# A fused stack of four graph layers: VectorE's work ahead of each message loop in another order

**Trace summary.** How to read it: one execution, slowest core, us unless ns; L and a number is a source line. 1 busy time by engine, 2 the same in 40 slices (tenths; PEclk the granted TensorE clock), 3 DMA queues, 4 the chain that set the end, 5 groups by cost and what they waited for, 6 DMA issues and landing times.

```text
span 4714.0 us, 89945 instructions
## 1 busy us (share of the span) xinstructions
PE 3386.3 (72%) x19852; PEld 2679.0 (57%) x19853; DVE 2636.6 (56%) x8701; ACT 1385.5 (29%) x3324; POOL 2742.4 (58%) x2814
## 2 busy tenths in 40 slices
PE   6986664888881877677776867777678866663877
PEld 3665553777761776455554744555476544443775
DVE  6333334566630356877774467777643366666364
ACT  2321110000010422333334733333275344443411
POOL 0147777777766730567775737777573377773720
PEclk9998886555565889888887988888798655555997
DMA  9224433222230994677777747777773212125983
GB/s 294 79 94 132 133 128 92 51 53 53 53 25 4 392 290 120 176 184 188 185 188 143 198 114 188 185 182 191 142 196 88 105 50 52 51 51 84 400 258 88
DMA packets 666452, 669.48 MB, mean 142 GB/s; under 512 B 117649, under 2 KB 542970, under 8 KB 666249
## 3 DMA queue, kind: packets, MB, share of 16 engines
q0 software_dynamic: 134688, 357.94, 28.1%
q1 hardware_dynamic: 531690, 310.62, 24.2%
HBM read 434.62 MB, written 233.72 MB: 142 GB/s over the span
## 4 chain that ended last, share of the span: by engine, by line
PE 29%; issue 19%; POOL 17%; DVE 16%; DMA 12%; DVEq 5%; ACT 3%; POOLq 0%; ACTq 0%; SPq 0%
POOL records L756 8%; POOL arena L762 4%; PE psum L1881 4%; PE psum L2022 4%; DMA arena<-src_local_by_group 4%; PE psum L1878 3%; DVE arena L1315 3%; POOL arena L828 3%; DMA arena<-table_uw,gather_index_ring 2%; DVEq L1318 2%; DMA arena<-backward_messages,run_of_lane 2%; DVE arena L1415 2%; DVE arena L1331 2%; POOL arena L811 2%; DVE arena L1402 2%
## 5 line engine op out<-in xcount | busy, mean ns | idle before, releaser
L762 POOL DMA_INDIRECT arena<-table_uw,gather_index_ring x864 | 868.5, 1005 | 623.7 <-DVE gather_index_ring L1310 326.0
L1315 DVE TENSOR_TENSOR arena<-arena,psum 128x128 f32 (+1 forms) x1980 | 567.0, 286 | 447.0 <-PE psum L1881 162.2
L762 POOL DMA_INDIRECT arena<-table_y,gather_index_ring x432 | 410.2, 949 | 278.9 <-issue 121.0
L762 POOL DMA_INDIRECT arena<-x_in_rows,gather_index_ring x432 | 425.3, 985 | 141.4 <-issue 116.4
L756 POOL DMA_INDIRECT records<-arena,sort_index_ring x392 | 381.8, 974 | 198.6 <-issue 118.5
L1945 PE MATMUL psum<-arena 128*128 128x128 f32 x1728 | 331.7, 318 | 178.7 <-ACT arena L1012 165.7
L1935 PE MATMUL psum<-arena 128*128 x2592 | 459.9, 319 | 0.0
L1004 ACT ACTIVATE arena<-psum 128x256 bf16<-128x256 f32 x434 | 166.8, 384 | 808.1 <-PE psum L1927 808.1
L1945 PEld LDWEIGHTS psum<-arena 128*128 128x128 f32 x1728 | 246.5, 206 | 272.7 <-DVE arena L1315 237.0
L1927 PE MATMUL psum<-ident,arena 128*128 128x128 f32 x868 | 218.9, 341 | 220.0 <-issue 114.1
L2006 PE MATMUL psum<-arena 128*128 x2016 | 269.5, 299 | 116.9 <-DVE arena L1557 94.4
(11 more groups left out here) (300 smaller groups left out, 6606.6 us busy)
## 6 DMA issues: line engine op xcount, KB each, us to landing
arena<-src_local_by_group SPq DMA_DIRECT2D x252, 256.0 KB
backward_messages<-arena SPq DMA_DIRECT2D x108, 516.0 KB
arena<-source_rows SPq DMA_DIRECT2D x108, 512.0 KB
arena<-records SPq DMA_DIRECT2D x108, 512.0 KB, 4.3
source_rows<-arena SPq DMA_DIRECT2D x1, 27648.0 KB
arena<-table_uw,gather_index_ring POOLq DMA_INDIRECT x864
arena<-ea_in_rows SPq DMA_DIRECT2D x98, 128.0 KB
table_y<-arena SPq DMA_DIRECT2D x25, 384.0 KB
```

What stands on the lines that cost most here:

```text
L762: pool.indirect_dma_start(out=gat_sb[:, n, k, 0:wide], out_offset=None, in_=rows, in_offset=bass.IndirectOffsetOnAxis(ap=gring[:, 2 * n + ...
L1315: dve.tensor_tensor(slot, slot, ps, ALU.add).then_inc(p_added, 1)
```

**Timings so far.**

| what | value |
|---|---|
| median of 3 runs | 4713.01 us |
| profiled execution, its own time | 4716.24 us |
| its span | 4714.0 us |
| busy: PE, DVE, ACT, POOL | 72%, 56%, 29%, 58% |
| chain that ended last, largest shares | PE 29%, issue 19%, POOL 17%, DVE 16%, DMA 12% |
| POOL gathers between 2100 and 2200 us, within the first message loop | 71 |

**Reference program.**

```python
src, dst = edge_list[:, 0], edge_list[:, 1]
for w1, b1, w2, b2 in [m0, m1]:
    h_src, h_dst = node_emb[src], node_emb[dst]
    m_fwd = relu(concat([h_src, edge_emb, h_dst]) @ w1 + b1) @ w2 + b2
    m_bwd = relu(concat([h_dst, edge_emb, h_src]) @ w1 + b1) @ w2 + b2
    new_emb = node_emb + segment_sum(m_fwd, dst) + segment_sum(m_bwd, src)
    node_emb = relu(new_emb @ aw1 + ab1) @ aw2 + ab2
```

**Change tried.**

`split_table(L)` is called within `message(L)`, behind the lists, the clear and the one-hots of the first two pairs, and no longer ahead of `message(L)`. Its body is unchanged. The other engines' programs are unchanged.

```diff
             def message(L):
...
                 for h in range(2):
                     list_half(gring, srcidx, h, h * HALF, L.idx_ready)
                 clear(L)
                 hot(0, 0)
                 hot(0, 1)
+                split_table(L)
                 with dve.Fori(0, ITERS) as i:
...
-            def split_table(L):
-                st = S[f"uw{L.m}"]
-                for g in range(st.groups):
-                    b = slice(2 * g, min(2 * g + 2, NB))
-                    left = rest[:, g % 2, 0:len(range(NB)[b]) * 2 * D].rearrange("p (b f) -> p b f", f=2 * D)
-                    dve.wait_ge(st.out, st.out0 + g + 1)
-                    link(dve.tensor_tensor(left, lt[:, b, :], high_piece[:, b, :], ALU.subtract))
-                    link(dve.tensor_copy(mid_piece[:, b, :], left))
-                    dve.tensor_tensor(low_piece[:, b, :], left, mid_piece[:, b, :], ALU.subtract).then_inc(split_out, 1)
-                dve.wait_ge(split_out, (L.m + 1) * st.groups)
-
             for L in layers:
-                split_table(L)
                 message(L)
                 backward(L)
```

More of the change, by code:

```diff
@@ L1386, in linear, with split_table @@
                 dve.wait_ge(p.added, START + NCH)
+            def split_table(L):
+                st = S[f"uw{L.m}"]
+                for g in range(st.groups):
+                    b = slice(2 * g, min(2 * g + 2, NB))
+                    left = rest[:, g % 2, 0:len(range(NB)[b]) * 2 * D].rearrange("p (b f) -> p b f", f=2 * D)
+                    dve.wait_ge(st.out, st.out0 + g + 1)
+                    link(dve.tensor_tensor(left, lt[:, b, :], high_piece[:, b, :], ALU.subtract))
+                    link(dve.tensor_copy(mid_piece[:, b, :], left))
+                    dve.tensor_tensor(low_piece[:, b, :], left, mid_piece[:, b, :], ALU.subtract).then_inc(split_out, 1)
+                dve.wait_ge(split_out, (L.m + 1) * st.groups)
             def message(L):
```

**Forecast.** The prediction took VectorE, last to be ready, and late gathers to bound each message loop's start. Gains of 5 us in the first loop and 4 us in the second made 9 us, 4713 to 4704 us, range 4699 to 4709 us.

**Outcome.** New time over old: 0.998, so close to no change.

| | before | after | ratio of the fast runs (95%) |
|---|---|---|---|
| median of 15 runs each | 4713.53 us | 4704.2 us | 0.998 (0.9971 to 0.9989) |
| a second set, 35 and 12 runs | 4713.6 us | 4701.82 us | 0.9976 (0.9968 to 0.9985) |

A forecast was written before the change was run, and what follows sets the result against it.

The forecast's parts named there:

- VectorE is the last to be ready, and the table isn't: Around each message loop's start VectorE is ready last; the first gather, at 1908.96, was released by the list, not the table.
- The gathers start about 5.2 us earlier: GpSimd's gathers, freed from waiting for the list, start about 5.2 us earlier in both message loops.
- 4.7 us of VectorE work moves into idle time; 2.3 us of it stays won in the second loop: VectorE's work ahead of each loop: all 4.7 us fits in the first; the second's split ends about 2.4 us later.
- The first iteration should end earlier by the gathers' lead where the gathers bind: Each loop's first iteration ends 5.2 us earlier where gathers bind, up to 4.7 plus some 2 where VectorE does.
- 5 us in the first loop and 4 us in the second: Gains taken for the two message loops, 9 us together, 4713 to 4704 us.
- If only VectorE's own shift stays, it is 7 us: Smaller gain at both loop starts, 7 us instead of 9, if only VectorE's shift stays.
- Later iterations carry it through: Iterations after each loop's first carry the gains of 5 and 4 us through unchanged.
- a worse rhythm of 0.3 us in each iteration: Earlier gathers worsen the loop engines' rhythm: 54 iterations add 16 us against 9 won, giving 4720 us; slower: chance 0.04.

**Why the forecast of 4704 us held, and which of its terms did not.**

**The main cause.** The kernel is faster by 9.3 us in one set of runs (4713.53 to 4704.2 us) and by 11.8 us in another (4713.6 to 4701.82) because both message loops finish their first iteration sooner: the second iteration begins 4.7 us earlier in the first loop and 6.4 us earlier in the second, 11.1 us in all. These distances are measured from a mark that the change doesn't touch, the end of ScalarE's embedding ahead of each loop. Two things bind that first iteration, and the later one decides. In every loop in which VectorE waited for gathers, the second iteration began 30.6 to 32.4 us after the first gather. Wherever it waited for none (the changed kernel's second loop, and both loops with only the lists moved ahead of the split), it began 24.2 to 24.7 us after TensorE's first transpose, which needs the split and the one-hots. The change moves both: the first gather by 6.4 to 6.6 us in each loop, the first transpose by 4.4 us in the first loop and 2.4 us in the second. With the lists alone ahead of the split the kernel took 4707.96 us against 4713.6 (the interval of that ratio, 0.9983 to 1.0, just reaches no change; the traces show 6.7 us of the 11.1). With the clear and the one-hots alone ahead of it, it took 4715.13 us, no gain. Both together gave 11.8 us, so a good part of the gain comes only when both are moved. With the lists handed out last, all else as before, it took 4723.05 us.

**"VectorE is the last to be ready, and the table isn't": right.** Before, the first gather was released by the list at 1908.96 us; afterwards by the table's last store, 19.7 us behind the mark instead of 26.1.

**"The gathers start about 5.2 us earlier": too small.** They start 6.4 to 6.6 us earlier. The forecast took 4.0 us to landing from the end of the store's issue. The trace has 4.06 us from the issue's beginning (1903.36 to 1907.42 us), and the issue itself is 1.26 us long. The 4.0 us also belonged to the six stores of 512 KB, while the last store is one of 64 KB; those two landed in 3.8 us, so this hardly mattered.

**"4.7 us of VectorE work moves into idle time; 2.3 us of it stays won in the second loop": right as a mechanism, the loop entries less so.** All of it fits ahead of the first split (12.22 us of idle time are left of 16.78), and the second split starts 2.2 us late (forecast 2.4). But VectorE enters the loops only 3.7 and 1.5 us earlier: its idle time just ahead of the loop grew from 0.64 and 0.94 us to 1.54 and 1.92 us. TensorE's first transpose in the first loop starts at 1913.01 us, ahead of that entry at 1914.44, so it doesn't wait for it; what the longer idle time costs VectorE itself no run separates.

**"The first iteration should end earlier by the gathers' lead where the gathers bind": only 4.7 us of a lead of 6.4 arrived.** In the first loop the second iteration came 30.6 us after the first gather before and 32.4 us after it in the changed kernel. Of these 1.8 us, 0.9 lie in gathers that took longer to issue (the 3rd, 10th and 12th kept GpSimd 1.39, 1.28 and 1.06 us, where 0.94 to 0.99 was usual before), and 0.8 in the last gather that VectorE waited for, which came 5.9 us after it was begun instead of 5.2. Why single gathers take longer to issue stays open. The forecast had no such term; its lead was too small by about as much, and so its 5 us for this loop came out near the 4.7 by luck.

**"5 us in the first loop and 4 us in the second": the second was mis-sized.** The first gave 4.7 us and the second 6.4. The forecast let the second loop's late split cap its gain, with too little for the first iteration itself: freed of waits for gathers, that went from 27.4 us to 22.4, the length of any later one. In the first loop the gathers still bind (a wait of 1.9 us is left), and its first iteration went only from 26.3 to 25.4 us.

**"If only VectorE's own shift stays, it is 7 us": not so.** With the clear and the one-hots ahead of the split and the lists behind it, VectorE enters the loops 3.8 and 1.8 us earlier and waits for gathers instead: 4715.13 us against 4713.6, nothing won.

**"Later iterations carry it through": held on average.** From the beginning of the second iteration to that of the last, 25 iterations, the kernel before took 572.7 and 573.4 us in its two loops, and the changed one 572.9 and 576.2 in one trace, 565.3 and 573.6 in the other. Single iterations in them last 24 to 25.5 us instead of some 22.5, and the last but one takes 27.0 to 30.9 us in every trace; why wasn't looked into. The way in which the forecast might have failed, a worse rhythm of 0.3 us in each iteration, would be 7.5 us over these 25 in each loop, and it isn't there.

So the forecast of 9 us rests on the right mechanism, and its closeness is in part luck: a gather lead of 5.2 us that was 6.5, set off in the first loop by slower gathers, and a second loop of 4 us that was 6.4. The traces' sum is 11.1 us; the two sets of runs, 9.3 and 11.8 us for the same two kernels, don't tell more closely how far off the sum was.

**What a gather takes.** The Trainium skill's page "DMA: Bandwidth & Descriptors", section "Anatomy of one DMA — SWDGE (gpsimd) path", puts a DMA issued by GpSimd at about 2.0 us fixed plus its bytes over 436e3 per us; an estimate by that page for a gather of 128 rows of 1 KB is 2.3 us. With the lists last, VectorE was released 2.8 us after the second gather began on GpSimd (1918.17 to 1920.98 us), so the trace is somewhat above it, and the measured 2.8 decides. For the seventh of the eight pairs, the last that VectorE waits for in a first iteration, it was more: 4.9 to 6.0 us, in every loop in which it waited. In the changed kernel's first loop the second gather of that pair began at 1924.64 us and VectorE, ready at 1928.64, was released at 1930.55. Had this gather taken 2.8 us as the first pair's did, no wait would be left there. So what keeps that first iteration is the late landing at its end, on top of the pace of the issue (mostly 0.95 us for a gather and 0.30 between two, some 20 us for 16). In these microseconds the loop's larger transfers run: by stretches of 3 us, the busy share of the DMA engines is 0.29 to 0.42 between 1911 and 1923 us and 0.85 or more between 1923 and 1929, when 512 KB of edge records are loaded and 516 KB of messages stored. That they delay the gathers is argued; no run took them away.

**What to carry to other kernels.**

Where a loop is fed by two engines, look at its first iteration on its own and compare it with a later one: an iteration longer by 3 to 5 us, with waits for one feeder, tells that the loop starts with too little lead. Hand out the small things that start other engines (here two index lists that take VectorE 0.25 us together: moved alone they gave 5.6 us, and 11.8 with the clear and the one-hots moved too) ahead of any long work that these engines don't need. Moving only the work of the engine that looks last may give nothing, as when the clear and the one-hots went ahead of the split and the lists stayed behind it: the next wait takes it back until both leads move together.

**What the runs showed of the hardware that wasn't expected.**

VectorE's entry into the loop takes a fixed time from the last instruction that its program waits for, whatever stands behind that wait. Idle time just ahead of the loop's first instruction varied from 0.43 to 1.93 us between the kernels. But counted from the end of the last instruction whose result the program waits for (the clear, or the split's last subtraction where the split comes behind the clear), the loop's first instruction began 1.53 to 1.55 us later in the first loop and 1.92 to 1.94 us later in the second, in all six traces, which hold five orders of the same work. In the kernel before, that instruction is the clear:

```profile
1908.84 2.85 DVE L1306 MEMSET arena<- 128x3350 f32 x1 [0.64 <-issue]
1911.72 0.88 DVE L1391 TENSOR_SCALAR arena<-iota,dst_local 128x128 f32<-128x128 f32 x4
1913.24 0.17 DVE L1409 COPY arena<-src_local 128x8 f32 x1 [0.64 <-issue]
```

The clear ends at 1911.69 and the loop begins at 1913.24, 1.55 us later, with the one-hots run in between. In the changed kernel the split ends at 1912.91 and the loop begins at 1914.44, 1.53 us later, with nothing in between. So the one-hots, which nothing waits for, cost the entry no time where they stood. The Trainium skill's "Advanced Engine Details and Errata", section "Sequencer Loop", has the sequencer put engine instructions into a queue and carry out control instructions itself. The rows agree with that: released from its last wait, the sequencer could do the loop's entry while queued instructions run. No run took the wait away, so that the wait is what holds the entry back is argued.

A store can be small and as late as a large one. The table's last store, 64 KB, released GpSimd 4.06 us after its issue began, and the six stores of 512 KB took 4.0 us to landing (median). Nor was it cheaper to issue: in the first loop of the changed kernel the first three pairs, 512 KB each, took SyncE 0.37 to 0.39 and 0.58 us, and the last pair, 64 KB each, 1.37 and 1.26 us. Why wasn't looked into.
